# Placing the split halves of three activations at other byte offsets from the weights in SBUF

**Profile.** How to read it: one execution, slowest core, us unless ns; L and a number is a source line. 1 busy time by engine, 2 the same in 40 slices (tenths; PEclk the granted TensorE clock), 3 DMA queues, 4 the chain that set the end, 5 groups by cost and what they waited for, 6 DMA issues and landing times.

```text
span 2286.2 us, 33097 instructions
## 1 busy us (share of the span) xinstructions
PE 2253.0 (99%) x10206; PEld 1858.2 (81%) x10206; DVE 1633.0 (71%) x2891; ACT 1384.2 (61%) x2015; POOL 126.6 (6%) x268
## 2 busy tenths in 40 slices
PE   5999999999999999999999999999999999999999
PEld 4888888888888888888888888877888888888887
DVE  7766666666666666666666666548888888888887
ACT  4767666676676667766676766664444444444443
POOL 2000001000010001000010000000000000000000
PEclk7999999999999999999999999999999999999999
DMA  3322222232232323222222322327776767676765
GB/s 116 127 113 110 110 110 113 107 119 110 101 119 112 117 102 119 110 112 109 110 118 102 119 110 103 127 102 244 235 228 230 230 230 234 231 232 227 236 224 193
DMA packets 125360, 343.08 MB, mean 150 GB/s; under 512 B 11498, under 2 KB 51602, under 8 KB 125330
## 3 DMA queue, kind: packets, MB, share of 16 engines
q1 hardware_dynamic: 123762, 341.78, 42.1%
q10 hardware_dynamic: 1568, 0.92, 0.2%
HBM read 174.88 MB, written 167.77 MB: 150 GB/s over the span
## 4 chain that ended last, share of the span: by engine, by line
PE 97%; DVE 0%; ACT 0%; DMA 0%; issue 0%; DVEq 0%; SPq 0%
PE bank L974 31%; PE bank L976 31%; PE bank L982 30%; PE bank L966 2%; PE bank L948 1%; PE bank L1101 1%; PE bank L958 1%; DMA z2d<-z_scratch 0%; DVE h1l L798 0%; ACT x_buf L539 0%; PE bank L1012 0%; PE bank L1031 0%; ACT z L495 0%; DVE h1h L796 0%; DVE h2l L889 0%
## 5 line engine op out<-in xcount | busy, mean ns | idle before, releaser
L495 ACT ACTIVATE z<-bank,bn_shift,bn_scale 128x512 f32<-128x512 f32 x1024 | 786.3, 777 | 469.0 <-PE bank L982 466.8
L796 DVE CAST h1h<-z 128x1024 fp32r<-128x1024 f32 x256 | 177.6, 694 | 523.6 <-PE bank L982 522.1
L629 ACT ACTIVATE h2h<-z2d 128x1024 fp32r<-128x1024 f32 x256 | 271.0, 1058 | 346.6 <-PE bank L982 340.2
L974 PE MATMUL bank<-h1h,w_hi 128*128 128x512 f32 x1024 | 411.0, 401 | 0.0
L974 PE MATMUL bank<-xh,w_hi 128*128 128x512 f32 x1024 | 402.7, 393 | 0.7 <-ACT xh L519 0.7
L976 PE MATMUL bank<-xh,w_lo 128*128 128x512 f32 x1024 | 402.6, 393 | 0.0
L974 PE MATMUL bank<-h2h,w_hi 128*128 128x512 f32 x1024 | 401.3, 392 | 0.1
L976 PE MATMUL bank<-h1h,w_lo 128*128 128x512 f32 x1024 | 400.3, 391 | 0.0
L976 PE MATMUL bank<-h2h,w_lo 128*128 128x512 f32 x1024 | 398.7, 389 | 0.0
L889 DVE TENSOR_TENSOR h2l<-z2d,h2h 128x1024 fp32r<-128x1024 f32 x256 | 313.0, 1222 | 91.0 <-ACT h2h L629 87.2
L798 DVE TENSOR_TENSOR h1l<-z,h1h 128x1024 fp32r<-128x1024 f32 x256 | 313.9, 1226 | 8.7
(11 more groups left out here) (96 smaller groups left out, 1808.1 us busy)
## 6 DMA issues: line engine op xcount, KB each, us to landing
z_scratch<-z SPq DMA_DIRECT2D x256, 512.0 KB, 2.6
z2d<-z_scratch SPq DMA_DIRECT2D x256, 512.0 KB, 4.2
x_ring<-in_x_dram SPq DMA_DIRECT2D x32, 512.0 KB, 4.3
x_scratch<-x_ring SPq DMA_DIRECT2D x32, 512.0 KB, 3.4
x_in<-x_scratch SPq DMA_DIRECT2D x32, 512.0 KB, 5.3
out_dram<-x_in SPq DMA_DIRECT2D x31, 512.0 KB, 4.8
w_raw<-in_L_ffn_W_dram SPq DMA_DIRECT2D x16, 256.0 KB, 2.9
w_raw<-in_L_ffn_Wo_dram SPq DMA_DIRECT2D x8, 256.0 KB, 3.2
```

The source lines that it names most:

```text
L495: return nc.scalar.activation(z, bank[:, b, :], ACT.Relu, bias=bn_shift[:, layer, i:i + 1], scale=bn_scale[:, layer, i:i + 1])
L629: nc.scalar.activation(h2h[:, e % 2, :], z2d[:, e % ZRING, :], ACT.Copy).then_inc(s_h2h, 1)
L796: nc.vector.tensor_copy(h1h[:, par], z1[:, par]).then_inc(s_h1h, 1)
L974: nc.tensor.matmul(dst, w_at(w_hi, n, e, c, h), hi[:, rows], start=(not seeded and c == 0), stop=False, skip_group_check=seeded)
```

**Starting point.**

| what | value |
|---|---|
| median of three runs | 2289.8 us |
| profiled execution, its time / its span | 2288.01 us / 2286.2 us |
| TensorE matmul (PE) busy | 2253.0 us, 99% |
| weight loads (PEld) busy | 1858.2 us, 81% |
| VectorE (DVE) busy | 1633.0 us, 71% |
| ScalarE (ACT) busy | 1384.2 us, 61% |
| mean granted TensorE clock | 0.993 |

**Reference program.**

```
x = x + gnn(layernorm(x), adj)                      # gated messages over adj and its transpose
x2 = layernorm(x)
w = softmax(mean(x2, 0) @ Wr + br)                  # one weight per row and expert
h1 = relu(bn1(einsum('bfd,edh->bfeh', x2, W1) + b1))
h2 = relu(bn2(einsum('bfeh,ehk->bfek', h1, W2) + b2))
y = einsum('bfeh,ehd->bfed', h2, Wo) + bo           # D = H = 256, E = 8
return x + einsum('bfed,fe->bfd', y, w)
```

**Change tried.** Padding tiles of 8 words go in front of `ident` and of `xh0`. The parts of x2, h1 and h2 become slices of somewhat larger tiles: each starts a number of 4-byte words behind the tile's start, and the two buffers of h1 and of h2 become tiles of their own. No instruction is added, taken out or changed in shape.

```diff
+        line_pad = sb("line_pad", [P, 8])
         ident = sb("ident", [P, P])
...
-        xh1 = sb("xh1", [P, HW], F32R)
-        xl1 = sb("xl1", [P, HW], F32R)
+        def shifted(alloc, name, words):
+
+            return alloc(name, [P, HW + 16 * (words // 16 + 1)], F32R)[:, words:words + HW]
+
+        xh1 = shifted(sb, "xh1", 2)
+        xl1 = shifted(sb, "xl1", 2)
         z1 = sb("z1", [P, 2, HW])
-        h1h = sb("h1h", [P, 2, HW], F32R)
-        h1l = sb("h1l", [P, 2, HW], F32R)
+        h1h = [shifted(sb, "h1h0", 16), shifted(sb, "h1h1", 32)]
+        h1l = [shifted(sb, "h1l0", 16), shifted(sb, "h1l1", 32)]
...
-            xh = [sba("xh0", [P, HW], F32R), xh1]
-            xl = [sba("xl0", [P, HW], F32R), xl1]
+            line_pad_x = sba("line_pad_x", [P, 8])
+            xh = [shifted(sba, "xh0", 4), xh1]
+            xl = [shifted(sba, "xl0", 4), xl1]
...
-        h2h = sb("h2h", [P, 2, HW], F32R)
-        h2l = sb("h2l", [P, 2, HW], F32R)
+        h2h = [shifted(sb, "h2h0", 12), shifted(sb, "h2h1", 64)]
+        h2l = [shifted(sb, "h2l0", 12), shifted(sb, "h2l1", 64)]
...
-                    layer(1, e, h, bank[:, 2 + h, :], h1h[:, e % 2], h1l[:, e % 2], s_h1l, v + 1).then_inc(s_l2, 1)
+                    layer(1, e, h, bank[:, 2 + h, :], h1h[e % 2], h1l[e % 2], s_h1l, v + 1).then_inc(s_l2, 1)
```

More of the change, by code:

```diff
@@ L628, in h2_hi @@
                     act.wait_ge(s_l3, n - 1)
-                nc.scalar.activation(h2h[:, e % 2, :], z2d[:, e % ZRING, :], ACT.Copy).then_inc(s_h2h, 1)
+                nc.scalar.activation(h2h[e % 2], z2d[:, e % ZRING, :], ACT.Copy).then_inc(s_h2h, 1)
             def copy_yT(d, par):
@@ L795, in split1 @@
                     dve.wait_ge(s_l2, u * KC - KC)
-                nc.vector.tensor_copy(h1h[:, par], z1[:, par]).then_inc(s_h1h, 1)
+                nc.vector.tensor_copy(h1h[par], z1[:, par]).then_inc(s_h1h, 1)
                 dve.wait_ge(s_h1h, u + 1)
-                nc.vector.tensor_tensor(h1l[:, par], z1[:, par], h1h[:, par].bitcast(F32),
+                nc.vector.tensor_tensor(h1l[par], z1[:, par], h1h[par].bitcast(F32),
                                         ALU.subtract).then_inc(s_h1l, 1)
@@ L888, in split_lo @@
                     dve.wait_ge(s_l3, n - 1)
-                nc.vector.tensor_tensor(h2l[:, e % 2, :], z2d[:, e % ZRING, :], h2h[:, e % 2, :].bitcast(F32),
+                nc.vector.tensor_tensor(h2l[e % 2], z2d[:, e % ZRING, :], h2h[e % 2].bitcast(F32),
                                         ALU.subtract).then_inc(s_h2l, 1)
@@ L994, in layer1 @@
                         pe.wait_ge(s_z1, u * KC - KC + h + 1)
-                    layer(0, e, h, bank[:, h, :], xh[par][:], xl[par][:], s_xl, t * KC + KC).then_inc(s_l1, 1)
+                    layer(0, e, h, bank[:, h, :], xh[par], xl[par], s_xl, t * KC + KC).then_inc(s_l1, 1)
             def layer2(v, e):
@@ L1083, in layer3 @@
                 for h in range(KC):
-                    ins = layer(2, e, h, bank[:, 2 * par + h, :], h2h[:, e % 2], h2l[:, e % 2], s_h2l, n + 1,
+                    ins = layer(2, e, h, bank[:, 2 * par + h, :], h2h[e % 2], h2l[e % 2], s_h2l, n + 1,
                                 seeded=True, last=(e == E - 1))
```

**Effect.** Slower: a run takes 1.6% more time than it did.

| | before | after |
|---|---|---|
| median | 2288.67 us (4 runs) | 2325.07 us (4 runs, 2322.29 to 2325.46) |
| ratio, 95% interval | 1 | 1.0157 [1.0141, 1.0172] |
| span of the profiled execution | 2286.2 us | 2323.2 us |
| mean granted TensorE clock | 0.993 | 0.993 |

The page of the kernel after: busy times of the engines, and the chain that ended last by engine. The earlier trace rows is answered by the second line.

The account below looks back on a forecast made before the run. The prediction took TensorE's 512-column matmul steps to bound the kernel: 2289.8 us plus 20 us for 3,072 slower matmuls and 4 us for those after a buffer change gave 2314 us, range 2265 to 2342.

Parts of the forecast that it names:

- TensorE alone sets the time: Whole kernel: the chain that ended last is 97% matmuls, so only the step between the 9,216 512-column matmuls counts.
- shifted writes of VectorE and ScalarE: VectorE and ScalarE write shifted tiles at unchanged sizes and have slack, so they were given nothing.
- the price of a place within a 64-byte line: Expert-layer matmuls: a distance from the weight blocks that is no whole 64-byte line costs 0.0067 us a matmul.
- the likeliest case: Only place within a line counts: odd x2 tiles and even layer 3 experts become slow, 3,072 x 0.0067 = 20 us.
- lag behind the other buffers: Matmuls just after a change of buffer step slowly too: 4 us added.
- Even x2 tiles were taken as unchanged: Even x2 tiles, already off a whole line at 224 bytes, are not among the matmuls that become slow: no term.
- The larger alternative of the prediction: Expert layers: every distance that is no multiple of 512 bytes is slow; nearly 7,700 matmuls pay, about 50 us.
- The strongest way to a faster kernel: h1 and odd h2, with weights on line starts, step faster: 31 us back against 24 lost, 2283 us; faster 0.25.
- the two other losses: Odd x2 tiles (16 x 96 matmuls) and even layer 3 experts (32 x 4 x 12) slow down, 20 us together.
- The 64-byte line in which the forecast reckoned: SBUF addresses: cost was reckoned by whether the distance from the weight blocks is a whole number of 64-byte lines.

**Why the time stayed in the predicted range and one term of the sum did not hold.**

The main cause, stated outright: a matmul of 512 columns steps (from its start to the start of the next) about 227 ns when its moving operand lies a multiple of 256 bytes from the weight blocks in SBUF, and about 229 to 233 ns at the other distances tried. The change moved odd x2, h1 (but for the low part of even experts) and h2 off that place, at the same granted clock (0.993 before and after), and nearly every nanosecond of the loss is in those 9,216 steps. With a pad kept in front of the weights and of `xh0` and every part put at a multiple of 512 bytes from the weights, the kernel took 2276.9 us, against 2325.1 us with the change: the mean over the six kinds of matmuls is 227.09 ns there and 232.24 ns with the change, and 5.15 ns x 9,216 = 47.5 of the 48.2 us between them. Against the kernel before it is 36.4 us, since that kernel already had its even x2 tiles at a dear distance (224 bytes, 233.45 ns).

The mean steps where high and low parts had one distance (256 was also tried with the high part at 0: 226.9 and 227.2 ns in h2). Each line is from the kernel in which that distance was set:

| distance, bytes | step, ns | where |
|---|---|---|
| 0 | 226.7 to 227.1, and 228.2 in even h1 experts, three of four of which start right behind shorter matmuls | all distances zero |
| 256 | 226.9, 227.3 | even and odd h2 |
| 64 | 228.9 to 229.4 | x2 and h1 |
| 48 | 231.6, 231.9 | even and odd h2 |
| 128 | 232.3, 232.4 | even and odd h2 |
| 8 | 233.2 to 233.4 | x2 and h1 |
| 192 | 233.3, 233.4 | h1 and x2 |
| 224 | 233.45 | x2 of even tiles before, with h1 at 0 |

Point by point:

- That TensorE alone sets the time held: 97% of the chain that ended last before and after. The shifted writes of VectorE and ScalarE, priced at nothing, cost nothing: 1633.0 and 1633.1 us busy on VectorE.
- That the trace of before already showed the price of a place within a 64-byte line, 6.7 ns a matmul from 1.40 against 1.36 us for six, held for the parts that were expected to pay it. Odd x2 tiles went from 226.83 to 233.26 ns, 9.9 us for a forecast 10; even h2 experts from 226.94 to 232.40 ns, 8.4 us for a forecast 10. That a price read at 224 bytes was also that of 8 bytes was luck: 48 bytes cost 5 ns and 64 bytes 2.
- The step that failed: the likeliest case took whole 64-byte lines for free, so h1 and the odd h2 experts would stay as they were, with 4 us for a lag behind the other buffers. They lost 5.9, 7.1 and 6.9 us, 19.9 us together. With the change cut to its whole lines, no part off a line start, the kernel still took 2317.3 us; with all of x2 and h1 at 192 bytes, one of h1's distances, it took 2314.4 us and stepped 233.3 ns. So 192 bytes, three whole lines, cost as much as 8 bytes.
- The lag behind the other buffers was right in kind, and 4 us was low for it. With h1 and odd h2 put back to 0, x2 left at 8 or 16 bytes and even h2 at 48, the first half of an h1 expert took 1.39 us and the second 1.36, and the steps of h1 and odd h2 were 229.15, 228.97 and 229.22 ns against 228.28, 227.69 and 227.07 before: 6.6 us over their 4,608 matmuls.
- Even x2 tiles were taken as unchanged. They went from 224 bytes to 16 and 80, and gained 1.6 ns a matmul, 2.5 us.
- The larger alternative of the prediction, every distance off a multiple of 512 bytes slow for 50 us, was nearer in kind and too dear: 256 bytes are as free as 0, 64 bytes cost only 2 ns, and the mixed distances of the change average 232.24 ns rather than 233.4.
- The strongest way to a faster kernel, weights and parts that start on a line, is refuted. With the first pad taken out everything lay 32 bytes lower, off the line start, at the same distances: 2323.5 us, and 99% of the steps, averaged by place in the expert loop, within 1 ns of the change's. With weights and parts all on such starts, at distance 0, h2 stepped 226.93 and 227.06 ns, as before (226.94 and 227.07).

So the rise was 36.4 us and not 24: 19.9 us stood where 4 had been put, less 2.5 us in even x2 tiles and 1.7 us by which the two other losses were put too high (20 against 18.3), which makes 11.7 of the 12.4 us more. The time fell in the range, 2265 to 2342 us, with some luck: more than half of the loss (19.9 of 35.7 us) is in parts that the likeliest case left as they were but for a lag.

The 64-byte line in which the forecast reckoned is not borne out: distances of 128 and 192 bytes are as dear as 8. How the distances of successive matmuls combine is not settled. High parts at 0 with low parts at 64 bytes stepped 230.4 to 231.2 ns; two thirds of 226.8 and one third of 229 would be 227.5. What in the memory or the array makes the difference was not tried: the runs show that it goes by relative addresses and not by the other engines' work. With every x2 and h1 part 8 bytes off, h1 stepped 233.3 ns both where VectorE and ScalarE were busy all through the step and where they and GpSimd were idle. That the weight blocks are what the distance counts from is inferred, as no run moved the weights against everything else, and a shift of all tiles by other than 32 bytes was not tried.

On what else touches SBUF: with all distances zero, h2 stepped 226.9 and 227.1 ns in the second pass, where DMA moved 231 GB/s, and x2 stepped 226.8 in the first pass at 113 GB/s. The Trainium skill, page "SBUF — State Buffer", section "Terms", says that DMA reaches SBUF through ports apart from the engines' and cannot conflict with them; the trace agrees. The page "TensorE: Matmul & The Clock Gate" of the Trainium skill, section "Step-by-step: what each phase is for", gives TensorE two independent read ports, one for the streamed operand and one for weights; two ports did not make the steps independent of where the two operands lie, as 226.7 against 233.3 ns shows, and the measurement decides.

**What to carry to other kernels.**

Where weight blocks and moving operands alternate on a TensorE that never waits, compare the start-to-start step per buffer, not per line of code: two buffers with the same instructions and different steps are a reason to look at their addresses. Here, put every moving operand a multiple of 256 bytes from the weight blocks, by adding up the allocations or padding one; in this kernel one pad of 72 words in front of `xh0` gave 11.6 us, 0.5% of the time (with a pad of 8 words in front of the weights as well; taking that pad out of the change moved its time only from 2325.1 to 2323.5 us). High and low parts may differ if both are at such a multiple (0 with 256 bytes stepped 226.9 and 227.2 ns); 0 with 64 stepped 230.4 to 231.2, more than either alone.

**What was not expected of the hardware.**

- A start only 8 bytes off cost as much as one 192 bytes off (233.2 to 233.4 and 233.3 ns), 64 bytes cost about a third as much on top of 226.7, and 256 nothing.
- The absolute start of weights and operands, on a 64-byte line or half a line off, made no difference of 1 ns in 99% of the averaged steps while the distances stayed.
- Matmuls carry the past with them: after a part at a dear distance, one at 0 needs about five to ten matmuls to be back at 226.7 ns (one h1 expert in full, ns: 233, 235, 229, 232, 231, then 227 and 226); with 64 bytes everywhere in x2 and h1 the steps cycle through 232, 226 and 229 ns, the same in nearly every expert.
